# Grouping the score products of two units, shorter filler, and a new division of the small work in a fused adaLN attention and FFN kernel

## The edit

Scores of units u and u+1 are issued together, then their rounds of maxima, then `pv` of u-2 and u-1. `direct` now holds for the last pair of all alone, so GpSimd sums 15 pairs instead of 12. The filler at the start is 24 + 9 products instead of 24 + 14, without the wait for x; two fillers of 2 follow each of P and S of the first modulation part, and the first turns of x stand one use later. Group 0's maxima are turned into S instead of M; the rows of maxima of the other groups are turned at unit 4 of a group instead of 6, and copied by VectorE. The rows of ones of groups 2 and 3 move from GpSimd to ScalarE, at the kernel's start. The low part of the query weights moves from GpSimd to VectorE. Conversions, statistics, wp_lo subtractions and rounds of maxima are spread anew.

```diff
-PIECES_IN = {u: 1 for u in range(NKT, NKT + 2 * PIECES)} | {3 * NKT: 2, 3 * NKT + 1: 3, 3 * NKT + 2: 3}
+PIECES_IN = {u: 1 for u in range(NKT - 3, 2 * NKT + 5)} | {2 * NKT + 6: 1, 2 * NKT + 7: 1, 3 * NKT: 2, 3 * NKT + 1: 2, 3 * NKT + 2: 2}
...
-             ("K", 3, 1): 2, ("V", 3, 0): 6, ("P", 3, CB): 1, ("V", 3, 1): 6, ("P", 3, SB): 1}
+             ("K", 3, 1): 2, ("V", 3, 0): 6, ("P", 3, CB): 2, ("V", 3, 1): 6, ("P", 3, SB): 2}
...
-STATS_AT = (None, ("Q", 0, 0), ("V", 1, 0))
-NORM_AT = (("K", 0, 1), ("K", 1, 0), ("V", 1, 1))
+STATS_AT = (None, ("V", 0, 0), ("V", 1, 0))
+NORM_AT = (("Q", 0, 0), ("K", 1, 0), ("V", 1, 1))
...
-TURN_AT = NKT - 2
+TURN_AT = NKT // 2
...
-WP_LO_AT = (3, 3, 4, 5)
-
-STEP_ROUNDS = (2, 2, 2, 2, 2, 2, 0, 0) + (2, 2, 0, 0, 0, 0, 0, 0)
+WP_LO_AT = (1, 4, 6, 8)
+
+STEP_ROUNDS = (2, 0, 2, 0, 2, 0, 0, 0) + (2, 0, 2, 0, 0, 0, 0, 0) + (2, 0, 2, 0, 0, 0, 0, 0)
...
     def direct(j):
-        return 2 * j % NKT == NKT - 2
+        return j == PAIRS - 1
...
+    def turned_m(g):
+        return S[:, 0:2, :] if g == 0 else M
...
         pe.wait_ge(selectors_ready, 2)
-        pe.wait_ge(x_loaded[0], 16)
-        keep_clock(14, M[:, 0, 0:P])
+        keep_clock(9, M[:, 0, 0:P])
...
-                if use == ("S", 0, CA):
+                if use in (("P", 0, CA), ("S", 0, CA)):
+                    keep_clock(2, M[:, 0, 0:P])
+                if use == ("P", 0, SA):
                     turn_x(0, range(2))
-                if use == ("P", 0, SA):
+                if use == ("S", 0, SA):
                     turn_x(0, range(2, KT))
-                if use == ("S", 0, SA):
-                    keep_clock(4, M[:, 0, 0:P])
+                    keep_clock(2, M[:, 0, 0:P])
...
-        for u in range(UNITS):
+        for u in range(0, UNITS, 2):
             g, kt = u // NKT, u % NKT
-            rounds = rounds_of(u)
-            if kt > 0 or g == 0:
-                scores(u)
-                for n in rounds[:1]:
-                    max_scores(n)
+            rounds = [*rounds_of(u), *rounds_of(u + 1)]
+            if kt == 0 and g > 0:
+                pv(u - 2)
+            scores(u)
+            scores(u + 1)
+            for n in rounds:
+                max_scores(n)
...
             if u >= 2:
-                pv(u - 2)
-            if kt == 0 and g > 0:
-                scores(u)
-                for n in rounds[:1]:
-                    max_scores(n)
-            for n in rounds[1:2]:
-                max_scores(n)
-            if u >= 4 and u % 2 == 0:
+                if kt > 0 or g == 0:
+                    pv(u - 2)
+                pv(u - 1)
+            if u >= 4 and not direct((u - 4) // 2):
                 den((u - 4) // 2)
-            for n in rounds[2:]:
-                max_scores(n)
+            if kt == 0 and g > 0 and direct(u // 2 - 1):
+                den(u // 2 - 1)
...
-                turn_m(g + 1, rounds.start)
+                turn_m(g + 1, rounds_of(u + 1).stop)
...
+        for g in range(NHG, NG):
+            nc.scalar.activation(k_stack[g // NHG][STACK:STACK + 1, g % NHG, :, :],
+                                 ones[STACK:STACK + 1, 0:1].unsqueeze(2).broadcast_to([1, HG, SEQ]), ACT.Copy).then_inc(late_ones_ready, 1)
...
-                for part in (1, 2):
-                    pool.wait_ge(w_hi_ready[part], 1)
...
+                pool.wait_ge(w_hi_ready[2], 1)
+                pool.wait_ge(hT_lo_ready, KT)
...
-        for g in range(NHG, NG):
-            ones_row(g)
```

More of the change, by code:

```diff
@@ L235, in build @@
         "rden_ready", "ctx_ready", "ctx_hi_ready", "ctx_lo_ready"))
+    late_ones_ready = sem("late_ones_ready")
     last_lo_ready, x1_in_psum = sem("last_lo_ready"), sem("x1_in_psum")
@@ L535, in max_scores @@
                     wait_queries(pe, b)
-            if n == TURNED:
-                pe.wait_ge(mrow_ready, 1)
             wait(pe, max_done, n - 1)
@@ L546, in turn_m @@
             pe.wait_ge(nmax_ready, g + 1)
-            pe.wait_ge(max_done, rounds)
-            wait(pe, mrow_ready, g)
+            if g == 0:
+                pe.wait_ge(hT_full_ready, NCH * KT)
+                pe.wait_ge(hT_hi_ready, NCH * KT)
+            else:
+                pe.wait_ge(max_done, rounds)
+                wait(pe, mrow_ready, g)
             for r in range(HG * OT):
                 h, qt = r // OT, r % OT
-                mm = pe.transpose(M[0:1, r // 4, r % 4 * P:(r % 4 + 1) * P], nmax[:, g % 2, h, qt:qt + 1], ident[:, :])
+                mm = pe.transpose(turned_m(g)[0:1, r // 4, r % 4 * P:(r % 4 + 1) * P], nmax[:, g % 2, h, qt:qt + 1], ident[:, :])
             mm.then_inc(m_turned, 1)
@@ L560, in scores @@
                 pe.wait_ge(mrow_ready, g + 1)
-                pe.wait_ge(ones_ready, g + 1)
+                if g < NHG:
+                    pe.wait_ge(ones_ready, g + 1)
+                else:
+                    pe.wait_ge(late_ones_ready, g + 1 - NHG)
             wait(pe, exp_done, u - 1)
@@ L650, in _ @@
                 if use == FIRST_TURN:
-                    turn_m(0, TURNED)
+                    turn_m(0, 0)
         pe.wait_ge(hT_hi_ready, NCH * KT)
-        for u in range(UNITS):
+        for u in range(0, UNITS, 2):
             g, kt = u // NKT, u % NKT
-            rounds = rounds_of(u)
-            if kt > 0 or g == 0:
-                scores(u)
-                for n in rounds[:1]:
-                    max_scores(n)
+            rounds = [*rounds_of(u), *rounds_of(u + 1)]
[5 more added lines that the diff above has]
+                max_scores(n)
             if u == 2:
@@ L828, in evacuate, with copy_first_m @@
                 nc.scalar.activation(gate_raw[:, i - GA, :], bank, ACT.Copy).then_inc(bank_free[n % 2], 1)
[L830 to L833, removed]
+        def copy_first_m():
+            act.wait_ge(m_turned, 1)
+            nc.scalar.activation(q_stack[0][STACK:STACK + 1, 0, :, :].rearrange("p h t -> p (h t)"),
+                                 S[0:1, 0:2, :].rearrange("p h t -> p (h t)"), ACT.Copy).then_inc(mrow_ready, 1)
         def high_ctx(g):
@@ L857, in _ @@
                 if use == FIRST_TURN:
-                    copy_m(0)
+                    copy_first_m()
                 if use == ("V", 3, 0):
@@ L884, in _ @@
                 nc.scalar.activation(wp_hi[:, part, :], wp_raw[:, part, :], ACT.Copy).then_inc(wp_hi_ready, 1)
-            if kt == TURN_AT and g + 1 < NG:
-                copy_m(g + 1)
-            if kt == 5 and g >= 1:
+            if kt == 6 and g >= 1:
                 high_ctx(g - 1)
@@ L970, in take_max, with low_w @@
                 nc.vector.tensor_reduce(nmax[:, g % 2, :, :], half_max[:, g, :, :, :], AX.X, ALU.max, negate=True).then_inc(nmax_ready, 1)
-        def low_w():
-            dve.wait_ge(w_hi_ready[0], 1)
-            nc.vector.tensor_tensor(w_lo[:, 0, :, :], w_raw[:, 0, :, :], w_hi[:, 0, :, :].bitcast(FP32), ALU.subtract).then_inc(w_lo_ready[0], 1)
+        def low_w(part):
+            dve.wait_ge(w_hi_ready[part], 1)
+            nc.vector.tensor_tensor(w_lo[:, part, :, :], w_raw[:, part, :, :], w_hi[:, part, :, :].bitcast(FP32),
+                                    ALU.subtract).then_inc(w_lo_ready[part], 1)
         def split_x(ch):
@@ L989, in split_x, with copy_m @@
                     high(kt + 2)
+        def copy_m(g):
+            dve.wait_ge(m_turned, g + 1)
+            dve.wait_ge(mrow_ready, g)
+            nc.vector.tensor_copy(q_stack[g // NHG][STACK:STACK + 1, g % NHG, :, :].rearrange("p h t -> p (h t)"),
+                                  M[0:1, :, :].rearrange("p h t -> p (h t)")).then_inc(mrow_ready, 1)
         def invert(g, half):
@@ L1067, in _ @@
             evacuate(USE_AT[use])
-        low_w()
+        low_w(0)
         split_x(0)
-        stats_x(1, range(CT // 2))
+        low_w(1)
         for ch in range(NCH):
@@ L1075, in _ @@
                 evacuate(USE_AT[use])
-                if use == ("K", 0, 0):
-                    stats_x(1, range(CT // 2, CT))
+                if use[:2] == ("K", 0):
+                    stats_x(1, range(use[2] * CT // 2, (use[2] + 1) * CT // 2))
                 if use in NORM_AT:
@@ L1095, in _ @@
                 scale_ctx(g - 1, kt - 3)
-            if kt == 6 and g >= 1:
+            if kt == 7 and g >= 1:
                 for half in range(OT):
@@ L1100, in _ @@
                 scale_rows()
+            if kt == TURN_AT + 1 and g + 1 < NG:
+                copy_m(g + 1)
             for n in pieces_of(u):
@@ L1198, in _ @@
             if ch == 0:
-                for part in (1, 2):
-                    pool.wait_ge(w_hi_ready[part], 1)
-                    nc.gpsimd.tensor_tensor(w_lo[:, part, :, :], w_raw[:, part, :, :], w_hi[:, part, :, :].bitcast(FP32),
-                                            ALU.subtract).then_inc(w_lo_ready[part], 1)
+                pool.wait_ge(w_hi_ready[2], 1)
+                pool.wait_ge(hT_lo_ready, KT)
```

(2 more changed lines are left out.)

## What the kernel has to compute

```python
x = L0_attn_query                                   # (2, 1024, 512)
mod = (_silu(L0_c) @ L0_wmod).reshape(2, 6, 1, -1)
sa, ca, ga, sb, cb, gb = (mod[:, n] for n in range(6))
ga = (2 * (ga >= 0) - 1) * jnp.maximum(jnp.abs(ga), 0.25)   # gb alike
h = _layernorm(x) * (1 + ca) + sa
q, k, v = heads(h @ Wqkv.T)                         # 16 heads of 32
attn = softmax(q @ k.T / sqrt(32))
x = x + ga * ((attn @ v) @ Wproj.T + bproj)
h = _layernorm(x) * (1 + cb) + sb
W = lambda wq, s: (wq - 128.0) * s[:, None]         # integer weights
x = x + gb * ((silu(h @ Wg.T) * (h @ Wu.T)) @ Wd.T) # 1408 hidden
```

## Where the time went without the edit

| | before |
|---|---|
| time, median of 3 | 210.65 us (210.57 to 211.04) |
| profiled execution | 212.42 us, its slowest core's span 210.8 us |
| TensorE busy | 194.1 us (92%) |
| VectorE busy | 132.7 us (63%) |
| GpSimd busy | 104.5 us (50%) |
| ScalarE busy | 90.4 us (43%) |
| chain of waits | TensorE 78%, VectorE 7%, issue 4%, DMA 3% |
| attention stage on TensorE | about 106.6 to 162.1 us of the span |

### One profiled run, no edit

One profiled execution on the slowest core, in us unless ns is written; L12 is line 12 of the kernel. 1 busy time (PEld: TensorE's weight loads), 2 busy tenths in 40 slices (PEclk: granted clock), 3 DMA queues, 4 the chain that ended last, 5 costly groups with the idle time before them and its releaser, 6 DMA issues.

```text
span 210.8 us, 4549 instructions; the slowest of 8 cores (207.5 to 210.8 us)
## 1 busy us (share of the span) xinstructions
PE 194.1 (92%) x1476; PEld 149.1 (71%) x1476; DVE 132.7 (63%) x260; ACT 90.4 (43%) x133; POOL 104.5 (50%) x91
## 2 busy tenths in 40 slices
PE   5989779989999999899999999999999989999960
PEld 5967459968767997686664555556656788999940
DVE  5541997939977587767786299799923883111150
ACT  2013821531932653314395757687366053322210
POOL 7720376704650475069996769377644232222230
PEclk9999999999999999999999999999999999999995
DMA  4999994987975696319299980692000000000002
GB/s 65 306 295 324 358 336 112 233 173 213 214 236 188 135 219 164 131 22 224 58 232 307 331 325 10 222 319 111 0 3 0 3 3 0 3 0 0 3 5 103
DMA packets 8633, 31.54 MB, mean 150 GB/s; under 512 B 2080, under 2 KB 3104, under 8 KB 6816
## 3 DMA queue, kind: packets, MB, share of 16 engines
q1 hardware_dynamic: 6512, 27.80, 44.2%
q0 software_dynamic: 1024, 2.62, 5.8%
q10 hardware_dynamic: 1072, 0.80, 1.5%
HBM read 22.82 MB, written 0.52 MB: 111 GB/s over the span
## 4 chain that ended last, share of the span: by engine, by line
PE 78%; DVE 7%; issue 4%; DMA 3%; SPq 3%; ACT 2%; POOL 0%; DVEq 0%; ACTq 0%; POOLq 0%
PE S L565 9%; PE A L578 8%; PE S L721 8%; PE M L541 8%; PE M L630 5%; PE M L731 5%; PE A L594 4%; PE A L461 3%; DMA k_stack<-stage 3%; PE A L426 3%; PE A L452 3%; PE A L454 3%; PE A L453 3%; PE S L446 3%; SPq L279 3%
## 5 line engine op out<-in xcount | busy, mean ns | idle before, releaser
L965 DVE TENSOR_REDUCE half_max<-M 128x1 f32<-128x512 f32 x64 | 42.9, 688 | 18.3 <-PE M L541 17.2
L878 ACT ACTIVATE probs<-S 128x1024 f32<-128x1024 f32 x32 | 32.6, 1026 | 15.6 <-PE S L565 9.9
L1227 POOL TENSOR_TENSOR psum<-probs 128x1024 f32<-128x1024 f32 x12 | 28.6, 2382 | 15.0 <-ACT probs L878 14.6
L541 PE MATMUL M<-k_stack,q_stack 96*128 96x512 f32 x64 | 27.3, 429 | 1.3 <-DVE half_max L965 1.3
L565 PEld LDWEIGHTS S<-q_stack,k_stack 97*128 97x128 f32 x128 | 17.9, 188 | 9.2 <-issue 8.6
L565 PE MATMUL S<-q_stack,k_stack 97*128 97x256 f32 x128 | 22.5, 298 | 0.2
L1041 DVE TENSOR_SCALAR_CACHE_REDUCE ffn_w_r<-ffn_int 128x704 fp32r<-128x704 uint32 x24 | 20.1, 880 | 0.3 <-DMA ffn_int<-wd 0.3
L578 PE MATMUL A<-probs,v 128*32 128x256 f32 x256 | 19.6, 389 | 0.0
L721 PEld LDWEIGHTS S<-xs,ffn_w_r 128*128 128x128 f32 x144 | 18.3, 190 | 1.2 <-issue 0.5
L721 PE MATMUL S<-xs,ffn_w_r 128*128 128x256 f32 x144 | 18.7, 282 | 0.4 <-ACT gsil L904 0.4
L541 PEld LDWEIGHTS M<-k_stack,q_stack 96*128 96x128 f32 x64 | 12.0, 188 | 9.8 <-issue 9.4
(11 more groups left out here) (136 smaller groups left out, 389.9 us busy)
## 6 DMA issues: line engine op xcount, KB each, us to landing
wmod_sb<-wmod SPq DMA_DIRECT2D x6, 1024.0 KB, 10.8
xin<-x SPq DMA_DIRECT2D x4, 1024.0 KB, 10.2
k_stack<-stage SPq DMA_DIRECT2D x32, 128.0 KB, 4.0
ffn_int<-wg SPq DMA_DIRECT2D x1, 2816.0 KB, 14.5
ffn_int<-wu SPq DMA_DIRECT2D x1, 2816.0 KB, 21.3
ffn_int<-wd SPq DMA_DIRECT2D x1, 2816.0 KB, 13.1
k_stack<-stage POOLq DMA_DIRECT2D x16, 128.0 KB, 3.8
wp_raw<-wproj SPq DMA_DIRECT2D x1, 1024.0 KB, 7.3
```

Source lines behind the costliest of these rows:

```text
L541: pe.matmul(M[:, n % 2, :], q_stack[b][0:STACK, hg, h, qt * P:(qt + 1) * P], k_stack[b][0:STACK, hg, h, half * BANK:(half + 1) * BANK], st ...
L878: nc.scalar.activation(probs[:, u % PSLOTS, :, :].rearrange("p h t -> p (h t)"), S[:, u % 2 * 2:u % 2 * 2 + 2, :].rearrange("p h t -> p (h ...
L965: nc.vector.tensor_reduce(half_max[:, g, h, qt, half:half + 1], M[:, n % 2, :], AX.X, ALU.max).then_inc(max_done, 1)
L1227: nc.gpsimd.tensor_tensor(psum2[:, j % 2, :, :], probs[:, 2 * j % PSLOTS, :, :], probs[:, (2 * j + 1) % PSLOTS, :, :], ALU.add).then_inc(p ...
```

## Timing with the edit

The kernel now needs 2.4% more time.

The changed kernel takes 216.10 us (median of 4 runs, 215.57 to 216.97) against 210.84 us (210.57 to 212.22) for the kernel before on the same chip: ratio 1.024, 95% interval 1.018 to 1.030. It is slower. Some executions here are some per cent longer than the others of the same kernel, most of them with cores of one die at a lower granted clock, and they are left out of the ratios. The profiled execution took 215.85 us, its slowest core, core 5, spans 214.3 us.

A forecast was written before the change was run, and what follows sets the result against it. The prediction took TensorE to bound the kernel, busy 194.1 of 210.8 us. Its terms, 1.3 + 4.2 + 1.3 - 1.8 = 5.0 us less, gave 205.7 us, range 203.6 to 208.9.

The forecast's parts named there:

- The start: Filler products at the kernel's start: 38 become 33, two turns of x replaced; 1.9 us off, 1.3 counted.
- The doubt about saturated transfers: At the start, transfers are saturated from 10 to 30 us, so only 1.3 of 1.9 us were counted.
- Grouped scores: Attention: two score units together take a pair from 2.91 to 2.53 us; 11 of 16 pairs counted, 4.2 us less.
- fewer direct denominators: Attention: three double denominators of 0.86 us become one of 0.43 each, 1.3 us less.
- New waits: Attention: little slack for GpSimd's 15 sums and ScalarE, and VectorE blocked by weight conversions; 1.8 us lost for both.
- The blocked conversions: VectorE meets weight conversions from unit 5 on before their load has landed, blocking maxima; part of the 1.8 us.
- The wp_lo subtraction that has to be waited out: On GpSimd, a wp_lo subtraction between two sums has to be waited out; no size of its own given.
- The strongest way to the other side: Attention: GpSimd's sums stretched or queued, all 16 pairs at 3.4 us or more; about 212 us; slower by over 0.2%: 0.09.

## Looking back

### Why the prediction was wrong

Forecast was 205.7 us (203.6 to 208.9), 5 us faster; measured were 216.1, 2.4% slower.

**Main cause.** In the attention stage TensorE waits for VectorE, on the slowest core 2.5, 0.9 and 6.7 us, and after the longest wait it runs at half clock for 2 us more; together they are the 12 us by which the stage is longer than the 53.2 us it takes without them. The longest wait is for the copy of group 3's row of maxima. Two products of 128x512 with both inputs in SBUF stand before it in VectorE's in-order queue, and they met GpSimd's pair sums: 2.64 and 2.88 us, where they had lasted 0.69 each. With the products moved behind the copy and nothing else altered, the changed kernel took 209.44 us, 1.2% less than the kernel before. With the products in their place but reading one SBUF input each, which leaves out the gate factors, they took 0.69 and 0.68 us, the wait fell from 6.74 to 2.63 us and the time to that of the kernel before (ratio 1.001).

**The start: 1.3 us less. Right.** The filler went from 11.54 to 9.89 us on core 0, the second partial sum started 2.0 us earlier there (forecast 1.9), and on the mean of the cores the first scores start at 102.1 instead of 103.2 us, 1.1 us earlier. The doubt about saturated transfers was in place: on the slowest core TensorE waits for the second block of modulation weights until 15.95 us.

**Grouped scores: 4.2 us less; fewer direct denominators: 1.3 us less. Right.** A pair without maxima went from 2.91 to 2.58 us (forecast 2.53). With the conversions placed as before, the copy on ScalarE and the products behind the turn, TensorE waits for nothing in the stage, and it takes 53.2 us on core 5 instead of 60.1, and on core 0 53.2 instead of 59.5. That is 6.3 to 6.9 us less. Two rounds of maxima have left the stage for the one before it, some 0.9 us of this, so 5.4 to 6.0 us are left for both terms, where 5.5 were forecast.

**New waits: 1.8 us for GpSimd's sums and VectorE's conversions together. This is the step that failed**, by size and by what was in it. The waits were 10.1 us and brought 2.0 us of half clock. The blocked conversions were seen, and their 2.5 us are real: with the conversions placed as before that wait is gone, and three executions took 213.9 us on their mean, 2.3 less than the changed kernel. That is already more than the 1.8 us for everything; the long wait stayed. What was not counted is the copy of the rows of maxima, new on VectorE, which puts TensorE's next group of scores behind everything that VectorE's queue holds; with the copy on ScalarE again the kernel took 213.56 us, ratio 1.004 instead of 1.024. Nor was it counted that rounds of maxima, moved into group 2 of the attention stage, would put two unrelated VectorE instructions 6.9 us instead of 1.0 us behind the group's first scores, and so out of a gap of GpSimd's into two of its sums. The wp_lo subtraction that has to be waited out was named in the prediction; it does hold up one of these sums, by 1.2 us, and makes the two run without a pause.

**The strongest way to the other side** was named as GpSimd's sums that run late, ending at 212 us. The sums did not run late: GpSimd stood idle for 22.8 us ahead of them, and each took 2.41 us on average. They did harm through what they held up on VectorE. Whether three sums fewer would have spared it was not run; the two sums in question are not among the three added ones.

Each repair by itself, in points of the ratio to the kernel before, from 1.024: the stretching taken away 2.3, the products behind the copy 3.6, the copy on ScalarE 2.0, the conversions as before about 1.4. All three repairs together (products, copy, conversions) give 4.1. They do not add up, since TensorE then meets the next wait in line. The 0.5 between the products behind the copy alone (0.988) and all three (0.983) lies within the intervals of the two.

### What to carry to other kernels

When TensorE gets faster in a stage, look at the in-order queue of every engine that feeds it, and put the one instruction that TensorE waits for ahead of background work, not behind it; a copy moved to an engine with "free" time waits for all that this engine has queued. An instruction that starts later than before can meet work of another engine that it never met: list the VectorE instructions with two SBUF inputs on or ahead of the critical path, and keep them out of the stretches where GpSimd works without a pause. Compare the durations of the same VectorE instruction across the trace: what was 0.69 us long in one place and 2.64 in another was here a wait recorded as work.

### What the runs showed of the hardware

- VectorE's product of two SBUF inputs, 128x512, lasts 0.69 us alone and up to 2.88 us beside GpSimd's sums of 128x1024; a scaling of the same size with one input lasts 0.69 us in the same place. The weight conversions, also with one input, kept their 0.88 us under the sums.
- GpSimd is held up less: the sum that starts 0.6 us before the first product ends is recorded with 2.84 us instead of 2.38.
- TensorE's clock after a wait: behind 6.73 to 6.77 us the eight scores took 2.04 to 2.05 us on every core, behind 4.18 to 4.56 us between 1.43 and 2.05, behind 0.9 us 1.19. Where it was 2.6 us they took 1.18 to 1.19, but 1.92 and 1.45 on two cores behind 2.2 us, so the length of one wait alone does not set it. With the copy on ScalarE, behind 2.7 to 2.9 us, four scores took 0.71 us on cores 4, 6 and 7 and 0.94 on core 5. The fall adds about 2 us to a wait of 6.7.
